# Zero products on TensorE in the head of a conditioned state-space block, and between the five pieces of its modulation's last part

## The chip, the core and the metric

The kernel runs on one core of one Trainium2 chip. The metric is the device time of one execution in microseconds (us), as the median of the runs; lower is better. TensorE's clock has two levels that matter here, 1.2 GHz (a granted clock of 0.50 in the profile) and 2.4 GHz (1.00).

## What is computed

Sixteen sequences of 256 steps and 256 features go through one block, each with a condition vector of 256 numbers:

```python
mod = t @ Wm + bm                      # 6 x 256 per sequence
shift_a, scale_a, gate_a, shift_ff, scale_ff, gate_ff = split(mod, 6)
y_mod = ln(y) * (1 + scale_a) + shift_a
a_y = s5(y_mod, ...)                   # Bu, complex scan over time, 2 Re(C x) + D u
y = y + gate_a * a_y
scale_c, shift_c = split(t @ Wc + bc, 2)
y_norm = ln(y) * (1 + scale_c) + shift_c
y_mod = y_norm * (1 + scale_ff) + shift_ff
h = gelu(y_mod @ W1 + b1)              # 256 -> 1024
return y + gate_ff * (h @ W2 + b2)     # 1024 -> 256
```

## The kernel before

The sixteen sequences go in eight groups of two (512 columns). Each engine has one instruction list in an order written out by hand, and semaphores tie the lists together. A large product is made of three fp32r products (`split_product`: low weights by high data, high by low, high by high), because each operand is split into a high part and a remainder.

For one group g the work on TensorE is: `turn_x` (transposes of the normalised rows `xn` into `ps_p`), `sum_drive` (the drive of the scan, 6 products of 256 columns for each sequence), `sum_states` (the output of the scan, 6 products of 256 columns for each sequence), `turn_y1` (transposes for the second layer norm's statistics), `turn_yn` (transposes of its result), and then `f1` and `f2`, the feed-forward part: 8 slices each, 6 products of 512 columns a slice. Groups overlap: while `f1` and `f2` of group g run, the scan of later groups is made on VectorE (DVE), ScalarE (ACT) and GpSimd (POOL).

Before the first `f1` there is a head, which has little TensorE work and long chains on the other engines. TensorE's list in it is, in this order: `modulate_scale`, `modulate_shift`, `modulate_gate` (8 fp32 products of 16 columns each, waiting for a piece of the matrix `wall`), `turn_x(0,0)`, `modulate_drive`, `turn_x(0,1)`, `sum_drive(0,0)` and `(0,1)`, `modulate_rest(0)` to `(4)` (5 pieces of 8 products of 16 columns, the rest of the modulation, which no one needs until `make_rest` on DVE), `sum_states(0,0)` and `(0,1)`, `turn_x(1,0)`, `turn_y1(0,0)`, `turn_x(1,1)`, `turn_y1(0,1)`, `sum_drive(1,0)` and `(1,1)`, `turn_yn(0,0)` and `(0,1)`, `sum_states(1,0)` and `(1,1)`, `turn_x(2,0)`, `turn_y1(1,0)`, and `f1(0,0)`.

The chain on the other engines that these steps stand in: DVE's constants and statistics, POOL's `normalise_x`, ACT's `high_u`, DVE's `low_u`, the rotation, the scan (L464), `back_cos` and `back_sin` (L469, L474, semaphore `rotated_back`), `make_state`, `high_state`, `low_state` (L492, semaphore `state_low`), then after `sum_states` DVE's `make_y1` (L500), and after `turn_y1` the statistics (`stats_of_y1`, L514, semaphore `stats_b_made`), POOL's `rstd_of_y1` (L321, semaphore `off_b_made`), ACT's `normalise_y1` (L848), `turn_yn`, `make_v`, `high_v`, and DVE's `low_v`, for which `f1(0,0)` waits. On TensorE, L973 to L975 are the three products of `split_product`, L1013, L1052 and L1062 the transposes of `turn_x`, `turn_y1` and `turn_yn`, L1069 the products of the modulation.

Of the kernel before, what the change touches and what calls it, by code (L numbers as in the profile page):

```python
# [5 lines left out]
F32 = mybir.dt.float32  # L6
# [5 lines left out]
P = 128  # L12
# [19 lines left out]
def cond_seq_kernel(nc, pk_in, bt_in, cab_in, wall_in, xr_in, xt_in, w1_in, w2_in, out):  # L32
# [4 lines left out]
    SEQ = 2  # L37
# [15 lines left out]
    with ExitStack() as ctx:  # L53
        def sb(name, shape, dt=F32):
            return ctx.enter_context(nc.sbuf_tensor(name, shape, dt))

        def sem(name):
            return ctx.enter_context(nc.semaphore(name))

        ps_h = ctx.enter_context(nc.psum_tensor("ps_h", [P, 2, GT], F32))  # L60
# [71 lines left out]
        hh, hl = sb("hh", [P, HS, GT], F32R), sb("hl", [P, HS, GT], F32R)  # L132
# [51 lines left out]
        scanned = sem("scanned")  # L184
        z_swapped = sem("z_swapped")
        rotated_back = sem("rotated_back")
# [7 lines left out]
        stats_b_made = sem("stats_b_made")  # L194
        var_b_made = sem("var_b_made")
        rstd_b_made = sem("rstd_b_made")
        off_b_made = sem("off_b_made")
# [7 lines left out]
        h_high = sem("h_high")  # L205
        h_low = sem("h_low")
        f2_done = sem("f2_done")
        out_made = sem("out_made")

        HIGH, LOW = slice(0, S), slice(S, P)  # L210
# [4 lines left out]
        def slot(s):  # L215
            return slice((s % SEQ) * L, (s % SEQ + 1) * L)

        def bank(ps, s, d):
            return ps[:, s % SEQ, d * L:(d + 1) * L]

        def drive_bank(s):

            return bank(ps_q if s < SEQ else ps_p, s, 0)
# [16 lines left out]
        def tile_of(i, j):  # L240
            return i * TS + j
# [155 lines left out]
        def _(dve):  # L397
# [183 lines left out]
            dve.memset(two_pi[LOW, :], -TWO_PI_BELOW).then_inc(vec_consts, 1)  # L581
            dve.memset(half_pi[:, :], HALF_PI).then_inc(vec_consts, 1)
            dve.memset(decay[:, L:L + 1], 0.0).then_inc(vec_consts, 1)
            dve.wait_ge(vec_consts, VEC_CONSTS)
            dve.wait_ge(pk_loaded, 16)
            step('rest', dve.tensor_scalar(c(1), vec(V_LS), E_REST, 1.0, ALU.mult, ALU.add))
# [384 lines left out]
        def _(pe):  # L971
            def split_product(dst, wh, wl, ah, al, start, stop):
                pe.matmul(dst, wl, ah, start=start, stop=False)  # L973
                pe.matmul(dst, wh, al, start=False, stop=False)  # L974
                return pe.matmul(dst, wh, ah, start=False, stop=stop)  # L975
# [41 lines left out]
            @of_group  # L1017
            def sum_drive(g, i):
                s = SEQ * g + i
                if s == 0:  # L1020
                    pe.wait_ge(b_low, 1)
                if g >= 1:
                    pe.wait_ge(e_made, s + 1)
                for kt in range(ND):
                    pe.wait_ge(u_low, ND * s + kt + 1)
                    last = split_product(drive_bank(s), bth[:, kt, :], btl[:, kt, :], uh[:, kt, slot(s)], ul[:, kt, slot(s)],
                                         kt == 0, kt == ND - 1)
                last.then_inc(bu_summed, 1)

            @of_group  # L1030
            def sum_states(g, i):
                s = SEQ * g + i
                if s == 0:
                    pe.wait_ge(c_low, 1)
                if g == 0:
                    pe.wait_ge(e_made, s + 1)
                pe.wait_ge(state_low, g + 1)
                for d in range(ND):
                    cs = slice(d * P, (d + 1) * P)
                    last = split_product(bank(ps_p, s, d), cth[:, cs], ctl[:, cs], state_h[:, slot(s)], state_l[:, slot(s)],  # L1040
                                         True, True)
                last.then_inc(a_summed, 1)
# [13 lines left out]
            @of_group  # L1056
            def turn_yn(g, i):
                s = SEQ * g + i
                pe.wait_ge(yn_made, s + 1)
                for d in range(ND):  # L1060
                    for j in range(TS):
                        last = pe.transpose(bank(ps_q, s, d)[:, j * P:(j + 1) * P],  # L1062
                                            yn[:, tile_of(i, j), d * P:(d + 1) * P], ident[:, :])
                last.then_inc(yn_turned, 1)

            def modulate(ps, a, b, at=0):
                for t in range(a, b):
                    for kt in range(ND):
                        last = pe.matmul(ps[:, at + (t - a) * NB:at + (t - a + 1) * NB], wall[:, t, kt, :], t_cols[:, kt, :],  # L1069
                                         start=(kt == 0), stop=(kt == ND - 1))  # L1070
                return last

            def modulate_scale():
                pe.wait_ge(pk_loaded, 16)
                pe.wait_ge(wall_loaded[0], 16)
                modulate(ps_h[:, 0, :], SCALE_A, SHIFT_A).then_inc(scale_summed, 1)

            def modulate_shift():
                pe.wait_ge(wall_loaded[1], 16)
                modulate(ps_h[:, 1, :], SHIFT_A, GATE_A).then_inc(shift_summed, 1)  # L1080

            def modulate_gate():
                pe.wait_ge(wall_loaded[2], 16)
                modulate(ps_ff[:, 1, :], GATE_A, SHIFT_F).then_inc(gate_summed, 1)
# [9 lines left out]
            def modulate_rest(i):  # L1094
                if i == 0:
                    pe.wait_ge(wall_loaded[3], 16)
                    pe.wait_ge(scale_made, 1)
                last = modulate(ps_h[:, 0, :], SHIFT_F + 2 * i, SHIFT_F + 2 * i + 2, 2 * i * NB)
                if i == 4:
                    last.then_inc(mod_summed, 1)  # L1100

            modulate_scale()
            modulate_shift()
            modulate_gate()
# [3 lines left out]
            sum_drive(0, 0)  # L1108
            sum_drive(0, 1)
            modulate_rest(0)  # L1110
            modulate_rest(1)
            modulate_rest(2)
            modulate_rest(3)
            modulate_rest(4)
            sum_states(0, 0)
            sum_states(0, 1)
            turn_x(1, 0)
# [2 lines left out]
            turn_y1(0, 1)  # L1120
            sum_drive(1, 0)
            sum_drive(1, 1)
            turn_yn(0, 0)
            turn_yn(0, 1)
            sum_states(1, 0)
            sum_states(1, 1)
# [98 lines left out]
```

## Time and profile before

| | us |
|---|---|
| median of 3 runs | 265.75 |
| lowest, highest | 264.99, 266.22 |
| the profiled execution's own time | 266.57 |
| its span, first to last instruction | 264.8 |
| TensorE busy | 243.9 (92%) |
| DVE, ACT, POOL busy | 191.3, 180.3, 88.0 |
| TensorE waits in the head: for `yn` | 7.2, in 2 |
| for `wall` by DMA | 6.2, in 2 |
| for `state_l`, for `skip` | 1.4, 1.4 |

A row of the timeline has start, duration, engine, line, operation, output and inputs, and in brackets the idle time before it with what ended it. A product's recorded duration is longer than its share of a dense stream, since products overlap; the distance between starts is what each one costs. The granted clock is written in full speeds: 0.50 is 1.2 GHz.

### The profile page before, as it was taken

How to read it: one execution, taken by the hardware profiler on the slowest of the kernel's cores; microseconds unless marked ns; L12 is line 12 of the kernel's file. 1: busy time of each engine (PE TensorE's matmuls, PEld its weight loads, DVE VectorE, ACT ScalarE, POOL GpSimd, SP SyncE). 2: the span in 40 equal slices, each digit the busy share in tenths (PEclk: the TensorE clock that was granted, in tenths of full speed). 3: DMA queues.
4: the chain of work that ended last, by engine and by line, in shares of the span. 5: the costliest groups of instructions: out<-in, count | busy, mean ns of one | idle time of the engine just before them, and what ended most of it. 6: DMA issues, size and time to landing. Idle time of an engine off the chain costs nothing.

```text
span 264.8 us, 3765 instructions
## 1 busy us (share of the span) xinstructions
PE 243.9 (92%) x1220; PEld 207.5 (78%) x1220; DVE 191.3 (72%) x460; ACT 180.3 (68%) x336; POOL 88.0 (33%) x139
## 2 busy tenths in 40 slices
PE   2898823999999999999999999999999999999993
PEld 2898823988888888888888888888888888887882
DVE  4889789796965997599848986798769865235322
ACT  3397168689849794979498857896589835667430
POOL 3629738730180309030911172025408201500000
PEclk9999995799999999999999999999999999999999
DMA  6999700410020001000020002000200020002002
GB/s 211 418 401 399 301 2 1 183 58 1 0 79 2 0 0 53 30 0 1 1 81 0 0 2 79 1 2 1 79 0 2 0 79 0 4 0 79 0 2 79
DMA packets 9299, 17.44 MB, mean 66 GB/s; under 512 B 832, under 2 KB 5056, under 8 KB 9152
## 3 DMA queue, kind: packets, MB, share of 16 engines
q1 hardware_dynamic: 8848, 16.78, 17.0%
q10 hardware_dynamic: 432, 0.43, 0.5%
q8 instruction: 10, 0.16, 0.3%
q14 instruction: 9, 0.07, 0.1%
HBM read 13.01 MB, written 4.19 MB: 65 GB/s over the span
## 4 chain that ended last, share of the span: by engine, by line
PE 86%; DVE 5%; ACT 2%; DMA 2%; issue 2%; POOL 1%; SPq 0%; DVEq 0%; POOLq 0%; ACTq 0%
PE ps_h L973 11%; PE ps_ff L973 11%; PE ps_h L975 11%; PE ps_ff L975 11%; PE ps_h L974 11%; PE ps_ff L974 11%; PE ps_p L1013 4%; PE ps_p L973 3%; PE ps_p L975 3%; PE ps_p L974 3%; PE ps_q L1062 3%; PE ps_q L1052 3%; DMA wall<-in_wall 2%; ACT yn L848 1%; PE ps_h L1069 1%
## 5 line engine op out<-in xcount | busy, mean ns | idle before, releaser
L795 ACT ACTIVATE h<-ps_h,pk 128x512 f32<-128x512 f32 x64 | 44.3, 692 | 49.0 <-PE ps_h L975 42.6
L527 DVE TENSOR_TENSOR hl<-h,hh 128x512 fp32r<-128x512 f32 x64 | 43.9, 687 | 25.0 <-ACT hh L796 24.8
L973 PE MATMUL ps_h<-vh,w1l 128*128 128x512 f32 x128 | 51.6, 403 | 0.0
L973 PE MATMUL ps_ff<-hh,w2l 128*128 128x512 f32 x128 | 51.5, 403 | 0.0
L975 PE MATMUL ps_h<-vh,w1h 128*128 128x512 f32 x128 | 50.2, 392 | 0.0
L975 PE MATMUL ps_ff<-hh,w2h 128*128 128x512 f32 x128 | 50.2, 392 | 0.0
L974 PE MATMUL ps_h<-vl,w1h 128*128 128x512 f32 x128 | 50.0, 390 | 0.0
L974 PE MATMUL ps_ff<-hl,w2h 128*128 128x512 f32 x128 | 49.9, 390 | 0.0
L796 ACT ACTIVATE hh<-ps_h,pk 128x512 fp32r<-128x512 f32 x64 | 43.9, 687 | 0.0
L314 POOL TENSOR_TENSOR var_b<-mv_b,ln_eps 128x4 f32<-128x4 f32 x8 | 1.9, 243 | 81.8 <-DVE mv_b L514 81.8
L975 PEld LDWEIGHTS ps_ff<-hh,w2h 128*128 128x128 f32 x128 | 24.0, 188 | 5.6
L975 PEld LDWEIGHTS ps_h<-vh,w1h 128*128 128x128 f32 x128 | 24.0, 188 | 5.6
L974 PEld LDWEIGHTS ps_ff<-hl,w2h 128*128 128x128 f32 x128 | 24.1, 188 | 4.6
L973 PEld LDWEIGHTS ps_h<-vh,w1l 128*128 128x128 f32 x128 | 24.1, 188 | 4.6 <-ACT hh L796 0.6
L973 PEld LDWEIGHTS ps_ff<-hh,w2l 128*128 128x128 f32 x128 | 24.1, 188 | 4.3
L974 PEld LDWEIGHTS ps_h<-vl,w1h 128*128 128x128 f32 x128 | 24.1, 188 | 4.2
L330 POOL TENSOR_SCALAR y<-y,gate_b 128x256 f32<-128x256 f32 x32 | 22.4, 710 | 0.0
L425 DVE SCALAR_TENSOR_TENSOR ul<-ps_p,mod,uh 128x256 fp32r<-128x256 f32 x32 | 13.9, 477 | 11.6 <-ACT uh L808 11.6
L308 POOL TENSOR_SCALAR xn<-xs,neg_a,rstd_a 128x256 f32<-128x256 f32 x32 | 22.1, 700 | 0.3
L536 DVE SCALAR_TENSOR_TENSOR y<-ps_ff,mod,y 128x256 f32<-128x256 f32 x32 | 13.3, 477 | 9.8 <-PE ps_ff L975 9.8
L295 POOL TENSOR_TENSOR var_a<-mv_a,ln_eps 128x4 f32<-128x4 f32 x8 | 2.5, 316 | 51.0 <-DVE mv_a L417 51.0
L808 ACT ACTIVATE uh<-ps_p,mod 128x256 fp32r<-128x256 f32 x32 | 13.5, 480 | 8.2 <-PE ps_p L1013 8.2
(145 smaller groups left out, 459.4 us busy)
## 6 DMA issues: line engine op xcount, KB each, us to landing
y<-in_xt SPq DMA_DIRECT2D x8, 512.0 KB, 10.6
out_y<-y SPq DMA_DIRECT2D x16, 256.0 KB, 2.5
xs<-in_xr SPq DMA_DIRECT2D x7, 512.0 KB, 12.3
wall<-in_wall SPq DMA_DIRECT2D x1, 1280.0 KB, 10.8
w<-in_w SPq DMA_DIRECT2D x2, 512.0 KB, 9.5
h<-in_w SPq DMA_DIRECT2D x2, 512.0 KB, 13.3
wall<-in_wall SPq DMA_DIRECT2D x3, 256.0 KB, 5.9
xs<-in_xr SPq DMA_DIRECT2D x2, 256.0 KB, 4.3
```

What stands on the lines that cost most here:

```text
L308: pool.tensor_scalar(xn[:, t, :], x_rows(s, j), neg_a[:, t:t + 1], rstd_a[:, t:t + 1], ALU.add, ALU.mult).then_inc(xn_made, 1)
L330: last = pool.tensor_scalar(y_cols(s, d), y_cols(s, d), of(gate_b2, d, s), 1.0, ALU.add, ALU.mult)
L425: dve.scalar_tensor_tensor(out=ul[:, d, slot(s)], in0=bank(ps_p, s, d), scalar=of(mod, SCALE_A + d, s), in1=uh[:, d, slot(s)].bitcast(F32) ...
L527: dve.tensor_tensor(hl[:, f % HS, :], h[:, f % HS, :], hh[:, f % HS, :].bitcast(F32), ALU.subtract)\
L536: last = dve.scalar_tensor_tensor(out=y_cols(s, d), in0=ps_ff[:, d, slot(s)], scalar=of(mod, GATE_F + d, s), in1=y_cols(s, d), op0=ALU.mul ...
L795: act.activation(h[:, f % HS, :], ps_h[:, f % 2, :], ACT.Gelu_apprx_tanh, bias=vec(V_B1 + f))
L796: act.activation(hh[:, f % HS, :], ps_h[:, f % 2, :], ACT.Gelu_apprx_tanh, bias=vec(V_B1 + f))\
L808: last = act.activation(uh[:, d, slot(s)], bank(ps_p, s, d), ACT.Copy, scale=of(mod, SCALE_A + d, s))
L973: pe.matmul(dst, wl, ah, start=start, stop=False)
L974: pe.matmul(dst, wh, al, start=False, stop=False)
L975: return pe.matmul(dst, wh, ah, start=False, stop=stop)
L1013: last = pe.transpose(bank(ps_p, s, d)[:, j * P:(j + 1) * P], xn[:, tile_of(i, j), d * P:(d + 1) * P], ident[:, :])
```

## The change

A block of 512 columns of `hh` is set to zero on DVE at the start. `keep_busy(n)` issues n products of that block by itself (128x128 weights, 512 columns, fp32r) into `ps_h[:, 1, :]`, whose contents nothing reads. Twelve go ahead of `modulate_scale`, two behind each piece of `modulate_rest`, and more with waits ahead of `sum_states(0,0)`, ahead of `turn_yn(0,0)` and between it and `turn_yn(0,1)`. In all 12 + 10 + 12 + 16 + 6 = 56 products. Nothing else moves.

```diff
+        zeros_made = sem("zeros_made")
...
             dve.memset(decay[:, L:L + 1], 0.0).then_inc(vec_consts, 1)
+            dve.memset(hh[:, 0, :].bitcast(F32), 0.0).then_inc(zeros_made, 1)
             dve.wait_ge(vec_consts, VEC_CONSTS)
...
+            def keep_busy(n):
+
+                for _ in range(n):
+                    pe.matmul(ps_h[:, 1, :], hh[:, 0, 0:P], hh[:, 0, :], start=True, stop=True)
...
+            pe.wait_ge(zeros_made, 1)
+            keep_busy(12)
             modulate_scale()
             modulate_shift()
             modulate_gate()
...
             sum_drive(0, 0)
             sum_drive(0, 1)
             modulate_rest(0)
+            keep_busy(2)
             modulate_rest(1)
+            keep_busy(2)
             modulate_rest(2)
+            keep_busy(2)
             modulate_rest(3)
+            keep_busy(2)
             modulate_rest(4)
+            keep_busy(2)
+            pe.wait_ge(scanned, 1)
+            keep_busy(6)
+            pe.wait_ge(rotated_back, 2)
+            keep_busy(6)
             sum_states(0, 0)
             sum_states(0, 1)
...
             sum_drive(1, 0)
             sum_drive(1, 1)
+            keep_busy(6)
+            pe.wait_ge(stats_b_made, SEQ)
+            keep_busy(6)
+            pe.wait_ge(off_b_made, 1)
+            keep_busy(4)
             turn_yn(0, 0)
+            keep_busy(6)
             turn_yn(0, 1)
```

## Rows read from the trace of the kernel before

**Rows 1.** The page: span, and granted clock in 40 slices of 6.6 us

```profile
span 264.8 us, 3765 instructions
...
PEclk9999995799999999999999999999999999999999
```

**Rows 2.** Windows: start:end and length, busy time (instructions) by engine, granted clock, DMA

```profile
17.24:25.79 8.55, 8.55 (x41) 8.44 (x40) 8.45 (x19) 7.19 (x15) 7.33 (x7) 1.00 1.04 399
...
34.50:36.60 2.10, 1.95 (x12) 1.54 (x12) 1.95 (x7) 1.55 (x4) 0.00 (x0) 1.00 0.00 0
36.60:39.20 2.60, 0.00 (x0) 0.00 (x0) 2.02 (x8) 1.33 (x3) 1.42 (x3) 1.00 0.00 0
39.30:49.50 10.20, 5.79 (x26) 5.28 (x27) 9.35 (x18) 7.44 (x15) 9.32 (x11) 0.50 0.00 1
49.60:60.00 10.40, 10.40 (x57) 8.83 (x56) 8.48 (x21) 8.41 (x17) 3.93 (x7) 1.00 0.40 153
```

**Rows 3.** TensorE's timeline, the modulation and the first transposes

```profile
5.26 1.86 PE L1069 MATMUL ps_h<-pk,wall 128*128 128x16 f32 x8 [5.26 <-DMA wall<-in_wall]
8.02 1.89 PE L1069 MATMUL ps_h<-pk,wall 128*128 128x16 f32 x8 [0.90 <-DMA wall<-in_wall]
...
11.66 1.09 PE L1013 MATMUL ps_p<-ident,xn 128*128 128x128 f32 x4
...
17.24 8.55 PE L1069 MATMUL ps_h<-pk,wall 128*128 128x16 f32 x40
```

**Rows 4.** TensorE's timeline, the first states and the second drive

```profile
27.22 0.55 PE L973 MATMUL ps_p<-state_h,ctl 128*128 128x256 f32 x1 [1.43 <-DVE state_l L492]
27.57 0.42 PE L974 MATMUL ps_p<-state_l,cth 128*128 128x256 f32 x1
...
29.71 0.41 PE L975 MATMUL ps_p<-state_h,cth 128*128 128x256 f32 x1
...
32.51 0.60 PE L1052 MATMUL ps_q<-ident,y 128*128 128x128 f32 x4
34.51 0.39 PE L973 MATMUL ps_p<-uh,btl 128*128 128x256 f32 x1 [1.40 <-ACT skip L820]
34.74 0.28 PE L974 MATMUL ps_p<-ul,bth 128*128 128x256 f32 x1
...
35.21 0.28 PE L975 MATMUL ps_p<-uh,bth 128*128 128x256 f32 x1
```

**Rows 5.** TensorE's timeline, the waits for yn and the first feed-forward products

```profile
41.05 1.11 PE L1062 MATMUL ps_q<-ident,yn 128*128 128x128 f32 x4 [4.51 <-ACT yn L848]
44.82 1.12 PE L1062 MATMUL ps_q<-ident,yn 128*128 128x128 f32 x4 [2.66 <-ACT yn L848]
...
49.73 0.48 PE L973 MATMUL ps_h<-vh,w1l 128*128 128x512 f32 x1
...
50.28 0.40 PE L975 MATMUL ps_h<-vh,w1h 128*128 128x512 f32 x1
...
50.98 0.40 PE L975 MATMUL ps_h<-vh,w1h 128*128 128x512 f32 x1
```

**Rows 6.** DVE's timeline: first wait, end of the state, end of the statistics

```profile
3.98 0.15 DVE L586 TENSOR_SCALAR sc<-pk 128x1 f32<-128x1 f32 x1 [2.58 <-DMA pk<-in_pk]
...
26.39 0.69 DVE L492 TENSOR_TENSOR state_l<-state,state_h 128x512 fp32r<-128x512 f32 x1
...
37.32 0.25 DVE L514 BATCH_NORM_AGGREGATE mv_b<-stats_b 128x2 f32<-128x6 f32 x2
```

**Rows 7.** POOL's timeline: the first normalised rows, and the offset of y1

```profile
10.24 2.38 POOL L308 TENSOR_SCALAR xn<-xs,neg_a,rstd_a 128x256 f32<-128x256 f32 x4
...
39.23 0.72 POOL L321 TENSOR_TENSOR off_b<-neg_b,rstd_b 128x4 f32<-128x4 f32 x1
```

**Rows 8.** The page, DMA issues: size, median us from issue to landing

```profile
wall<-in_wall SPq DMA_DIRECT2D x1, 1280.0 KB, 10.8
...
wall<-in_wall SPq DMA_DIRECT2D x3, 256.0 KB, 5.9
```

## The prediction

> **What bounds the kernel now.** I read the page first, for the shares, then the windows with the granted clock, then TensorE's timeline with the waits, then the other engines in the head. From 49.6 us on TensorE has no gap [rows 2]: three products of 512 columns take 50.98 - 50.28 = 0.70 us, 0.233 each [rows 5]. What reaches `f1(0,0)` earlier than 49.73 comes off the end one for one. Before that TensorE waits for chains on the other engines, and most of the head runs at half clock. The granted clock says so only for 39.30 to 49.50 (0.50) [rows 2]; for the first 32 us it says 1.00 [rows 1, 2], but the distances between starts deny it. Ten products of 256 columns take 29.71 - 27.57 = 2.14, 0.214 each; the same form later takes (35.21 - 34.74)/4 = 0.117 [rows 4]. 256 columns at 1.2 GHz are 0.213 us, so the head is at 1.2 GHz up to some point near 32.5, where four transposes fall to 0.60 from 1.09 [rows 3, 4]. Three readings about the clock matter for what follows. It did not rise while the 40 products of 16 columns filled TensorE's record completely for 8.55 us [rows 2, 3]. It rose after 5 us of full-width products and transposes [rows 4]. It stayed at 2.4 GHz over an emptiness of 1.40 us [rows 4] and was down by 39.30, after some 2.7 us without a product [rows 2].
>
> **The change, part by part.** *The zero block.* No row shows a set of 128x512. It lies between nothing and the 0.69 us of a DVE operation of that size [rows 6]; DVE then sits idle for 2.58 us until 3.98 in any case, so it costs the path nothing, and if that cover were gone, at most 0.7. The fillers start at about 2.0.
>
> *Twelve at the start.* A filler has the form of an `f1` product: 0.233 at full clock, and at half clock twice the 256-column distance, 0.43 (the rows hold no half-clock product of 512, so this is from the nearest form). Twelve end at 4.8 if the clock were up at once, at 7.2 if it never rises; with a rise on the way I take 6.4. The first modulation piece started at 5.26 and took 1.86 [rows 3]. Behind the fillers it ends at 7.3 if the clock is full, at 9.1 if half. The second waits for its DMA until 8.02 [rows 3, 8], so the first case hides the fillers and the second puts 1.0 us on the path. Behind that: the shift and gate pieces, back to back, end at 11.7 now; at full clock, by the transposes' 1.09 to 0.60 and less, they take half, and end at 9.8. Then `turn_x(0,0)` waits for two of four tiles on POOL (10.24 plus 2 x 0.6 = 11.45) and `turn_x(0,1)` for all (12.62) [rows 7]. Now `turn_x(0,0)` starts at 11.66 [rows 3], so the head gains only what the transposes and the little products between them give, 1.1 us at ACT's second `high_u`; with DVE's and ACT's order kept, 0.9 us of it arrives at `low_state`: its end moves from 27.1 [rows 6] to 26.2.
>
> *Two behind each piece.* 40 small products at half clock take 8.55, 0.214 each [rows 3]; with ten fillers, 8.55 + 10 x 0.43 = 12.85. At full clock it is 4.3 (half, from the transposes of the same weight size) + 2.3 = 6.6. They start near 16 (the last piece of `wall` lands at 4.73 + 10.8 = 15.5 [rows 8]) and end at 22.6, well ahead of 26.2: hidden, with 3.6 us to spare. At half clock they are not, which is the first rival.
>
> *Six and six ahead of `sum_states`.* Both sets of six take 1.4 at full clock; the second waits for `rotated_back` (about 23.7) and ends at 25.1, 1.1 before the state. Hidden.
>
> *What full clock gives behind it.* `sum_states` 12 x (0.214 - 0.117) = 1.2 us, of which DVE's `make_y1` sees all; the transposes of `turn_x(1,0)` and `(1,1)` some 0.45 each. `sum_drive(1,0)`, now 34.51 [rows 4], comes 2.1 earlier for that, 3.0 in all. From there to 39.30 the clock was full already.
>
> *Sixteen ahead of `turn_yn(0,0)`.* `stats_b_made` comes at 37.57 - 3.1 = 34.5 [rows 6], after the six before it (TensorE ends `sum_drive` at 36.6 - 3.3 = 33.3 [rows 2], plus 1.4 is 34.7: 0.2 late, harmless). The next six end at 36.1, before `off_b` at 39.95 - 3.1 = 36.85 [rows 7]. The last four take 0.93; `yn` needs 1.0 on ACT from there. Queued behind them is `turn_yn(0,0)`, for which ACT's `make_v` waits later in its list, so even 0.5 us late would be hidden. The six between the two `turn_yn` take 1.4 of a wait of 2.66 [rows 5]: hidden at full clock, and at half (2.6) just so.
>
> *And behind that,* where 39.30 to 49.50 was at half clock: `turn_yn(0,1)` 1.12 to about 0.6, the six products of `sum_states(1,0)` 0.6, and the transposes of `turn_x(2,0)` and `turn_y1(1,0)` 0.65. Sum 1.75.
>
> **Sum:** 0.9 + 2.1 + 1.8 = 4.8 us at `f1(0,0)`. What is late next there is POOL's `low_w2(3)`, on which the first gelu waits; it moves by 3.1 and eats slack, not time of TensorE. For executions where the first twelve end late I take off 0.2: 4.6. Against the profiled execution's 266.57 that is 261.97. The median of the runs stands 0.82 under that execution, so 261.2.
>
> **A rule weighed.** The fp32 weight load of the transposes is recorded with shorter times once the clock is full, and four transposes went from 1.09 to 0.60 us [rows 3, 4]. The Trainium skill, "TensorE: Matmul & The Clock Gate", section "LDWEIGHTS (loading the stationary operand)", has the load's time go by 1.2 GHz with no second form for the full clock. By that the modulation's pieces, bound by their loads, would not become shorter. The trace speaks against it here.
>
> **The rivals.** (1) *The clock is not up when the five pieces start.* Between the twelve fillers (end 6.4) and `sum_drive` (13.5) TensorE has only 24 products of 16 columns, two sets of transposes and waits of up to 1.6 us. For: full occupation by such small products did not raise the clock in 8.55 us [rows 2], so they may not keep it either. Against: the one fall shown came after 2.7 us with nothing at all, and 1.40 us did no harm [rows 2, 4]. Its price: the pieces end at 17.24 + 12.85 = 30.1 instead of 25.8. Both waits are then long satisfied and the twelve fillers follow, 2.8 to 5.1 us, say 3.9: `sum_states` starts at 34.0, 6.8 later than 27.22. Full clock behind it still gives 2.1 + 1.8 = 3.9. Net +2.9: 266.57 + 2.9 - 0.82 = 268.6, slower. The point from which it decides: `sum_states` is late once the pieces with their fillers end later than 27.2 less the time of the twelve.
>
> (2) *The clock is up at 16 us and falls among the pieces,* since each has twice as long in small products as in fillers. Two pieces at full clock (to 18.9), three at half (7.7, to 26.6) and twelve fillers, some 4.4: 31.0, 3.8 late, against 3.9 back: no change, 265.7.
>
> (3) *Zero products do not raise the clock,* so that only their time remains. Then the state products start at 35.2 at half clock, and the sixteen and six are late as well by some 3: about 8 + 3 = 11, 277. Nothing in the profile has zero operands; the columns stream all the same.
>
> (4) *The small products do not get shorter with the clock* (the rule above), at full clock otherwise: pieces 8.55 + 2.3 = 10.9 from 16.2 to 27.1, and the fillers 2.8: 29.9, +2.7 on `sum_states`, less 3.9 and some of the head: -1.5, 264.3.
>
> **How the numbers follow.** Forecast 0.50; (1) 0.33; (2) 0.12; (3) 0.03; (4) 0.02. The likeliest is 261.2, its own range 260.4 (the head gains all 1.1 and the chain 4.2) to 262.4 (the first twelve put 1.0 on the path). To hold 8 in 10 the range must reach rival (1) with its dearer end, the twelve fillers nearly all at half clock (+1.2): 260.4 to 269.6. A measurement of this kernel tells about 0.5%, 1.3 us, from no change. Faster: the forecast, (4), and a sixth of (2): 0.54. Same: most of (2), 0.08. Slower: (1), (3) and the rest, 0.38.
>
> **What would show it.** In the profile after: starts of fillers 0.43 apart at first and 0.22 to 0.23 later, and where that changes; eight small products at 1.7 (rival 1) or 0.9 us in the pieces; `sum_states(0,0)` at 26.3 and bound by `state_l` (forecast) or at 31 to 35 with no wait (rivals 1, 2); `f1(0,0)` at about 45 or at 52 to 53; the gapless part behind it of unchanged length, 215 us from `f1(0,0)` to the end. If that part changes length, or `f1(0,0)` waits for POOL or a DMA, the whole working is wrong, not one term.

## The result and the profile after

| | before | changed |
|---|---|---|
| median, us | 265.75 | 269.98 (268.13 to 270.35, 4 runs) |
| the profiled execution | 266.57 | 269.84 |
| its span | 264.8 | 268.0 |

The ratio is 1.0125 (95% interval 1.0093 to 1.0158): slower by 1.25%, where the forecast was 261.2 and faster. The median is 0.4 us above the range's upper end of 269.6. The quotient of the two medians, 1.016, is larger than the ratio; where the two differ, here and below, the ratio with its interval is the better figure. A ratio is taken over the executions within 1.5% of the fastest one of their kernel, so in e4, e6, e7, e8, e10 and e12 below it leaves out executions that the medians hold. Executions of one kernel differ here by 1.2 us (the kernel before, in its three) to 10.5 us (e12). Part of the reason shows where the same kernel was profiled twice (the change and e9): the clock's steps fell at another place of the kernel.

The page's span and granted clock of the changed kernel, and windows of the stretches in which its clock was up, at half, and up again (columns as in [rows 2]):

```profile
span 268.0 us, 3878 instructions
...
PEclk9855699999999999999999999999999999999999
```

```profile
8.00:11.30 3.30, 2.36 (x21) 2.26 (x21) 3.26 (x19) 0.97 (x2) 3.00 (x6) 1.00 1.04 412
11.40:31.80 20.40, 20.36 (x79) 18.55 (x80) 15.21 (x44) 11.82 (x24) 10.90 (x16) 0.50 1.00 391
31.90:53.00 21.10, 16.18 (x98) 12.83 (x97) 17.32 (x42) 13.05 (x27) 12.73 (x15) 1.00 0.01 2
```

The clock came up just ahead of 8, was down again by 11.4, and came back only behind 31.8. Ahead of 8 the windows would say 1.00 too, as in [rows 1]; the first twelve products deny it in TensorE's timeline, 5.28 us from 2.00 to 7.28, 0.44 each (a product of 512 columns takes 0.233 at full clock, [rows 5]):

```profile
2.00 5.49 PE L1071 MATMUL ps_h<-hh 128*128 128x512 f32 x12 [2.00 <-DVE hh L585]
7.28 2.18 PE L1076 MATMUL ps_h<-pk,wall 128*128 128x16 f32 x16
9.31 1.04 PE L1076 MATMUL ps_ff<-pk,wall 128*128 128x16 f32 x8
11.44 1.09 PE L1015 MATMUL ps_p<-ident,xn 128*128 128x128 f32 x4 [1.08 <-POOL xn L309]
...
17.03 1.72 PE L1076 MATMUL ps_h<-pk,wall 128*128 128x16 f32 x8
18.59 1.20 PE L1071 MATMUL ps_h<-hh 128*128 128x512 f32 x2
19.59 1.72 PE L1076 MATMUL ps_h<-pk,wall 128*128 128x16 f32 x8
...
28.83 4.87 PE L1071 MATMUL ps_h<-hh 128*128 128x512 f32 x14
33.53 0.28 PE L975 MATMUL ps_p<-state_h,ctl 128*128 128x256 f32 x1
...
39.08 0.38 PE L975 MATMUL ps_p<-uh,btl 128*128 128x256 f32 x1 [1.59 <-ACT skip L822]
...
53.03 0.47 PE L975 MATMUL ps_h<-vh,w1l 128*128 128x512 f32 x1
```

Against [rows 3 to 5] the reader sees four things. The full clock was spent on the modulation's first parts (8 small products in 1.04 instead of 1.87 us), and then TensorE waited 1.08 us for POOL; the clock fell near the end of that wait. A piece with its two fillers takes 19.59 - 17.03 = 2.56 us; without 8 small products at 0.214 [rows 3] that leaves 0.85 for the two, 0.427 for each filler at half clock. `sum_states` has lost its wait for `state_l` (1.43 in [rows 4]) and starts at 33.53 instead of 27.22. And `f1(0,0)` starts at 53.03 instead of 49.73; from there to the end it is 215.0 us in both. DVE's timeline has the state ready at nearly its old time (26.17 + 0.69 = 26.86, before 27.08) and the idle time that the lateness made:

```profile
1.46 0.48 DVE L585 MEMSET hh<- 128x512 f32 x1
...
26.17 0.69 DVE L493 TENSOR_TENSOR state_l<-state,state_h 128x512 fp32r<-128x512 f32 x1
...
34.52 1.66 DVE L501 SCALAR_TENSOR_TENSOR y<-ps_p,mod,y 128x256 f32<-128x256 f32 x4 [5.17 <-PE ps_p L977]
```

The chain of work that ended last now runs along TensorE from `turn_x(0,0)` to `sum_states`, over pieces and fillers alike:

```profile
17.23 1.52 PE ps_h L1076 x8
18.75 1.04 PE ps_h L1071 x2
...
28.99 4.71 PE ps_h L1071 x14
```

Between the two profiled executions: `sum_states` +6.3 us; from it to `sum_drive(1,0)` 5.55 instead of 7.29, -1.7; from there to `f1(0,0)` 13.95 instead of 15.22, -1.3; the rest 0. Sum +3.3; the two executions differ by 269.84 - 266.57 = 3.3, their spans by 3.2.

### The profile page after: what moved, and what is told of

Same layout as the page of the kernel before. It is cut to its first block, busy times and chain, and to the rows that moved or that the text cites. A ratio compares the mean times of both kernels' runs of the same rounds, so it can differ in the third digit from the quotient of the medians.

```text
span 268.0 us, 3878 instructions
## 1 busy us (share of the span) xinstructions
PE 255.5 (95%) x1276; PEld 214.7 (80%) x1276; DVE 191.8 (72%) x461; ACT 180.5 (67%) x336; POOL 88.8 (33%) x139
## 3 DMA queue, kind: packets, MB, share of 16 engines
HBM read 13.01 MB, written 4.19 MB: 64 GB/s over the span
## 4 chain that ended last, share of the span: by engine, by line
PE 88%; DVE 5%; DMA 2%; POOL 1%; issue 1%; ACT 1%; SPq 0%; DVEq 0%
PE ps_h L975 11%; PE ps_ff L975 11%; PE ps_h L977 11%; PE ps_ff L977 11%; PE ps_ff L976 11%; PE ps_h L976 11%; PE ps_h L1071 3%; PE ps_h L1076 3%; PE ps_p L1015 3%; PE ps_p L975 2%; PE ps_p L977 2%; PE ps_q L1064 2%; PE ps_q L1054 2%; PE ps_p L976 2%; DMA xs<-in_xr 2%
## 5 line engine op out<-in xcount | busy, mean ns | idle before, releaser
L1071 PE MATMUL ps_h<-hh 128*128 128x512 f32 x56 | 21.0, 527 | 2.7 <-DVE hh L585 2.0
L309 POOL TENSOR_SCALAR xn<-xs,neg_a,rstd_a 128x256 f32<-128x256 f32 x32 | 22.8, 722 | 0.3
## 6 DMA issues: line engine op xcount, KB each, us to landing
wall<-in_wall SPq DMA_DIRECT2D x1, 1280.0 KB, 10.5
```

The costliest lines, as they stand in the source:

```text
L309: pool.tensor_scalar(xn[:, t, :], x_rows(s, j), neg_a[:, t:t + 1], rstd_a[:, t:t + 1], ALU.add, ALU.mult).then_inc(xn_made, 1)
L1071: pe.matmul(ps_h[:, 1, :], hh[:, 0, 0:P], hh[:, 0, :], start=True, stop=True)
```

## The experiments

Theory A: the clock is lost between the first twelve products and the five pieces; so the ten among the pieces and the twelve behind run mostly at half clock and push `sum_states` past the state. The rivals put the loss on the first twelve, on the waits, or on a clock that falls even from full among the pieces. All kernels but e9 differ from the changed kernel as their diff says. The table has the medians, with the kernel before on the same chip (266.24 for the first four, 266.21 for the next, 265.48 for the last), and starts from each one's profiled execution.

| run | median | ratio to before (95%) | `sum_states` | `f1(0,0)` |
|---|---|---|---|---|
| e1 no fill in the pieces | 265.71 | 0.9972 (0.9936 to 1.0008) | 31.05 | 50.54 |
| e2 first twelve only | 265.78 | 0.9977 (0.9953 to 1.0001) | 26.72 | 48.41 |
| e3 second wait only | 265.63 | 0.9986 (0.9961 to 1.0012) | 26.57 | 47.26 |
| e4 bridged head | 266.49 | 0.9946 (0.9889 to 1.0003) | 27.00 | 46.55 |
| e5 eight before the pieces | 264.51 | 0.9928 (0.9895 to 0.9961) | 27.69 | 48.05 |
| e6 eight, bare pieces | 265.13 | 0.9949 (0.9910 to 0.9988) | 27.20 | 46.68 |
| e7 none before the states | 267.17 | 1.0004 (0.9958 to 1.0051) | 30.80 | 51.04 |
| e8 pieces moved | 266.67 | 1.0007 (0.9977 to 1.0037) | 27.94 | 49.94 |
| e9 the change again | 268.58 | 1.0112 (1.0056 to 1.0168) | 31.18 | 50.68 |
| e10 six before the pieces | 263.85 | 0.9932 (0.9906 to 0.9959) | 29.77 | 50.29 |
| e11 no first twelve | 268.82 | 1.0116 (1.0073 to 1.0159) | 35.47 | 54.96 |
| e12 four behind each piece | 273.44 | none given | 37.05 | 56.53 |

**e1, nothing among the pieces.**

```diff
             modulate_rest(0)
-            keep_busy(2)
             modulate_rest(1)
-            keep_busy(2)
...
             modulate_rest(4)
-            keep_busy(2)
```

> The changed kernel without the ten products among the five pieces; all other zero products stay. Theory A (the ten run at half clock, do not raise it, and are paid in full on the way to the state products): the pieces end at about 25.6 us, ten times 0.427 = 4.3 us earlier; the twelve behind them then start 3.2 to 4.3 us earlier, sum_states(0,0) at about 29.5 to 30.5 instead of 33.5, and the median falls to 265.5 to 267. Theory B (the ten are what brings the clock up in time, and the first twelve or the waits are the loss): without them the clock rises later, sum_states is no earlier than 32, the median stays at 269 or above.

Measured: 265.71, ratio 0.9972, against 1.0125 with the ten. In its timeline the 40 small products at half clock end where the twelve begin, and the states follow at 31.05:

```profile
18.23 8.55 PE L1076 MATMUL ps_h<-pk,wall 128*128 128x16 f32 x40
26.62 4.59 PE L1071 MATMUL ps_h<-hh 128*128 128x512 f32 x12
```

`sum_states` was expected at 29.5 to 30.5, so 31.05 is a miss. In this execution the second modulation part waited longer for `wall` (it started at 8.94, [rows 3] has 8.02), and the pieces started at 18.23, 1.2 us later than in the changed kernel (17.03). The terms close: 33.53 - 4.27 for the ten + 1.20 for the late start + 0.58 because the twelve now ran at half clock for longer (4.43 instead of 3.85) = 31.04. Theory B, that the ten bring the clock up in time, falls. Taking the ten away gives back 0.0153 of the time (1.0125 to 0.9972), 4.1 us, against 10 x 0.427 = 4.3: the whole loss and a little more. The profiled executions show only 2.5 us of it at `f1(0,0)` (50.54 against 53.03). That one is among the slower of e1's ten: four took 264.0 to 264.3, six 265.4 to 267.6, and none of the four was profiled.

**e2, the first twelve alone.** The ten, the six and six, and the sixteen and six are gone, with their waits.

```diff
             pe.wait_ge(zeros_made, 1)
             keep_busy(12)
             modulate_scale()
...
-            pe.wait_ge(scanned, 1)
-            keep_busy(6)
-            pe.wait_ge(rotated_back, 2)
-            keep_busy(6)
```

> Only the zero block and the first twelve products are kept. Theory A: they raise the clock for one stretch of about 3.4 us around the modulation's first parts, at 8 to 11.4 us, where POOL's normalised rows set the pace; nothing is gained and nothing lost: 265.5 to 266 in the median, the first piece of modulate_rest at 17.0 to 17.3. Theory B: they put up to 1 us on the path and the clock history they leave is harmful: 266.7 or above.

Measured: no loss, 265.78 as expected. The windows of its profile tell the clock's history in the head:

```profile
7.00:10.30 3.30, 2.88 (x26) 2.74 (x24) 3.23 (x19) 0.63 (x1) 2.27 (x4) 1.00 1.03 405
10.40:17.10 6.70, 5.94 (x27) 5.47 (x27) 5.73 (x28) 5.11 (x11) 1.69 (x3) 0.50 1.02 419
17.20:20.60 3.40, 3.40 (x32) 3.40 (x32) 3.33 (x10) 3.28 (x7) 2.64 (x4) 1.00 1.03 396
20.70:30.80 10.10, 5.58 (x27) 5.38 (x27) 8.59 (x16) 3.95 (x8) 8.01 (x11) 0.50 1.04 396
```

What the twelve raise is lost behind 10.3, though TensorE's record up to there is 87% busy (2.88 of 3.30). TensorE had then been idle for 0.5 us, since 9.87. In this execution the clock came up again behind 17.1, after the drive's full-width products. It was down again behind 20.6, while the small products still filled TensorE's record completely.

**e3, the second wait alone,** the sixteen and six around `turn_yn`; the first twelve, the ten, and the six and six are gone.

```diff
-            keep_busy(12)
             modulate_scale()
...
             keep_busy(6)
             pe.wait_ge(stats_b_made, SEQ)
```

> Only the zero block and the sixteen and six products around turn_yn(0,0) are kept. Theory A (each of these is hidden and holds the clock from the rise near 32.5 on): no fall at 39.3, f1(0,0) 1.8 us earlier, at about 48.0, and the median at 264.0 (263.6 to 264.4). Theory B (the products there delay turn_yn, which lies on the path): the clock is up but nothing comes off, 265.5 to 266.5.

```profile
20.70:30.60 9.90, 5.37 (x26) 5.18 (x26) 8.39 (x16) 3.91 (x8) 7.81 (x11) 0.50 1.04 398
31.00:47.20 16.20, 11.80 (x69) 9.00 (x68) 15.05 (x36) 12.48 (x26) 11.45 (x14) 1.00 0.02 8
```

The mechanism is as theory A has it: once up, the clock no longer falls in the wait for `yn`, where e2's kernel is at half from 37.7 to 47.9 like [rows 2]. From `sum_drive(1,0)` to `f1(0,0)` it takes 13.97 us, e2's takes 14.93, and the kernel before 15.22. The gain is 1.0 to 1.3 us, not 1.8, and the median cannot show it (-0.14%, interval on both sides of 1). The median was expected at 263.6 to 264.4; 265.63 lies in theory B's range. The profiled execution is the fastest of ten, so what the twenty-two products are worth over all executions is open.

**e4, a head without a hole.**

```diff
             modulate_scale()
+            keep_busy(2, ps_q)
             modulate_shift()
+            keep_busy(2, ps_q)
             modulate_gate()
+            keep_busy(4, ps_q)
             turn_x(0, 0)
             modulate_drive()
+            keep_busy(2, ps_q)
             turn_x(0, 1)
+            keep_busy(2, ps_q)
             sum_drive(0, 0)
```

> The changed kernel with twelve more zero products between the first modulation parts, the transposes and the first drive (2, 2, 4, 2 and 2, into a bank of ps_q that is free there). Theory A (the forecast failed only because the clock was lost between the first twelve and the pieces): if the clock rises at about 8 us it stays up through 16 us and through the five pieces, eight small products in a piece take 0.9 us, sum_states(0,0) waits for state_l at about 26.5, and the median is 261 to 262.5. Theory C (the clock does not survive the pieces even when it is up at their start, the prediction's second rival): the first pieces are short, later ones long, sum_states at 29 to 31, 265 to 267. Where the clock comes up late, the extra products cost up to 2.5 us on the way to the first drive, and all fall back to 269 or more.

```profile
8.20:26.00 17.80, 17.54 (x118) 15.50 (x118) 16.62 (x59) 12.90 (x25) 11.71 (x14) 1.00 1.02 403
26.00:46.50 20.50, 14.74 (x90) 11.60 (x90) 18.95 (x46) 13.01 (x27) 14.93 (x21) 1.00 0.29 109
```

```profile
12.23 0.60 PE L1015 MATMUL ps_p<-ident,xn 128*128 128x128 f32 x4
...
16.50 0.96 PE L1076 MATMUL ps_h<-pk,wall 128*128 128x16 f32 x8
17.30 0.71 PE L1071 MATMUL ps_h<-hh 128*128 128x512 f32 x2
17.85 0.96 PE L1076 MATMUL ps_h<-pk,wall 128*128 128x16 f32 x8
...
22.72 3.46 PE L1071 MATMUL ps_h<-hh 128*128 128x512 f32 x14
27.00 0.36 PE L975 MATMUL ps_p<-state_h,ctl 128*128 128x256 f32 x1 [0.82 <-DVE state_l L493]
```

(`ps_q` is the bank that the products write; `keep_busy` takes it as an argument there.) This is the forecast's world, in the execution that was profiled: clock up from 8 on, a piece with two fillers in 1.35 us, the pieces done by 22.7, `sum_states` waiting for the state again, 263.37 us. With the same 56 products and twelve more it stands 3.2 us under the profiled execution of the kernel before, where the change stands 3.3 over it, and under the fastest (265.04) of the 26 executions of the kernel before on its chip. So in the profiled executions the clock in the pieces goes with the sign. It doesn't hold in every execution: the five took 263.37, 264.02, 266.49, 267.44 and 268.45, and the twelve extra products delay `turn_x(0,0)` by 0.6 us (12.23 against 11.66 in [rows 3]). Over all five the quotient of the medians is 1.001, not 0.9946, and the 261 to 262.5 expected was reached by none. As a remedy it is unclear.

**e5 and e6, the fillers between the first drive and the pieces.** e5 has no first twelve, eight products ahead of the pieces, the ten kept, the six and six gone. e6 is the same with the ten gone and the six and six kept.

```diff
-            keep_busy(12)
             modulate_scale()
...
             sum_drive(0, 1)
+            keep_busy(8)
             modulate_rest(0)
```

> Of the changed kernel: no twelve at the start, eight zero products between the first drive and the pieces instead, two behind each piece kept, none ahead of the state products, the sixteen and six kept. Theory A (all hangs on the clock at the start of the pieces; full-width work from 13.9 us on raises it by 20 us at the latest, and the two behind each piece then hold it): a piece with its two fillers takes 1.35 us, the pieces end at 26 to 27.2, sum_states waits little and runs at full clock, f1(0,0) at 45.8 to 46.5, median 262 to 263.2. Theory C (the clock rises but falls again among the pieces): a piece goes back to 2.56 us, sum_states at 28.5 to 31, median 264.5 to 267.

> As the one before, but nothing among the pieces and the six and six ahead of the state products kept. Theory A (the pieces alone do not hold a clock that is up): it falls within them, 40 small products take 5 to 7.5 us instead of 4.4, the twelve behind run partly at half clock, sum_states at 27.5 to 30, median 263.5 to 266. Theory D (any product holds the clock once it is up, so fillers among the pieces are needless): the pieces take 4.4 us, sum_states at 27, median 262 to 263.

From e5's windows and timeline:

```profile
19.80:26.50 6.70, 6.70 (x51) 6.21 (x50) 6.63 (x11) 5.28 (x11) 6.45 (x5) 1.00 1.03 396
26.60:29.90 3.30, 3.30 (x15) 2.99 (x15) 2.18 (x6) 0.00 (x0) 1.45 (x7) 0.50 1.03 396
```

```profile
17.50 3.04 PE L1071 MATMUL ps_h<-hh 128*128 128x512 f32 x8
20.39 0.96 PE L1076 MATMUL ps_h<-pk,wall 128*128 128x16 f32 x8
```

e5 is faster than the kernel before, by 0.7%; the median of 264.51 is above the 262 to 263.2 expected, at the lower edge of theory C's range. The clock came up among the eight (2.89 us to the first piece, where eight at half clock would take 3.4), held for nearly all of the pieces, and was down again over their end and most of the first states. From e6's timeline:

```profile
18.40 4.53 PE L1076 MATMUL ps_h<-pk,wall 128*128 128x16 f32 x40
22.78 4.58 PE L1071 MATMUL ps_h<-hh 128*128 128x512 f32 x12
```

e6 went theory D's way in the profile and theory A's in the median (265.13). Its 40 bare products took 22.78 - 18.40 = 4.38 us, all at full clock, and the clock fell behind them instead (0.53 from 23.50 to 26.60). The execution profiled lost nothing by it, since the twelve there still ended at 27.2; it is the third fastest of ten, and the slower ones are unexplained. So that the two behind each piece hold the clock is not shown: here it held as long without them, and the ratios of e5 and e6 overlap.

**e7, none ahead of the states.**

```diff
             keep_busy(2)
-            pe.wait_ge(scanned, 1)
-            keep_busy(6)
-            pe.wait_ge(rotated_back, 2)
-            keep_busy(6)
             sum_states(0, 0)
```

> The changed kernel without the six and six ahead of the state products; the ten among the pieces stay. Theory A: the pieces end at 29.8 as before (28.83 plus two fillers at half clock, 0.85), sum_states starts there, 3.7 us earlier than at 33.5, but at half clock for a part of its run, so it gives back 1 to 1.5: f1(0,0) at 50 to 51, median 266.5 to 267.8. Theory B (the twelve are what brings the clock up for all that follows, so without them the later parts are slow too): median 269 or above.

```profile
30.80 0.41 PE L975 MATMUL ps_p<-state_h,ctl 128*128 128x256 f32 x1
```

Measured 267.17, ratio 1.0004. The median is within theory A's numbers; `sum_states` stands at 30.80, at half clock, 1.0 us later than the 29.8 expected, because the pieces started at 18.00 instead of 17.03 (`wall` was late here too). Against the change the ratio is 1.2% or 3.2 us less, net of the clock that the twelve raise for what follows. Seven of the ten executions took 267.1 to 268.1, among them the profiled one, and three 264.0 to 264.4. So either set without the other, the ten (this run) or the twelve (e1), leaves the time about where it was; both in a row, at half clock, are the loss.

**e8, the pieces elsewhere.** Two pieces behind `turn_y1(0,1)`, three behind `sum_drive(1,1)`, ten zero products in their old place. No twelve at the start, and 1, 1 and 2 zero products among the last three pieces in place of the six and six ahead of the wait for `off_b`.

```diff
             make_drive(1)
+            make_rest()
             scan(1)
...
             rstd_of_y1(0)
+            make_modulation()
             add_last_bias(0, 0)
```

> The five pieces leave the stretch between the first drive and the state products: two go behind turn_y1(0,1), three behind sum_drive(1,1), with DVE's make_rest behind make_drive(1) and POOL's make_modulation behind rstd_of_y1(0). In their old place stand ten zero products, and the six and six. No twelve at the start. Theory A: the clock is up by 21 us, sum_states(0,0) waits for state_l alone and starts at 26.6 to 27.2 at full clock, f1(0,0) at 45.8 to 46.8, median 262 to 263. Theory E (what the pieces do for mod is needed earlier than I think, and POOL and make_v become late): f1(0,0) above 47.5, with idle time on ACT ahead of v, 264 or more.

```profile
49.09 0.66 PE L1015 MATMUL ps_p<-ident,xn 128*128 128x128 f32 x4 [1.91 <-POOL xn L309]
```

Theory E. The clock was up from 17.1 to 50 (1.00 in that window), but TensorE then waited for POOL, which `make_modulation` now holds up from 39.66 to 43.1 on its way to the rows of the third group. The states stood at 27.94 and waited for `state_l`, which DVE made in 1.63 us from 26.17 instead of 0.69. At that time POOL ran `low_w2` (25.82 to 30.6), which in the changed kernel comes only at 31.04; that the one slowed the other was not tried. A full clock and no gain. (One execution took 275.59 and is unexplained.)

**e9 to e12, on one chip.** e9 is the changed kernel unaltered.

> The changed kernel once more, unaltered, beside the next three on one chip. Theory A: the clock is up for a stretch of some 3.4 us around the first modulation parts, then at half until 30 to 33; pieces of 2.56 us; sum_states at 33 to 34; 3.5 to 4.5 us over the kernel before, 269.5 to 270.5.

```profile
6.90:10.20 3.30, 2.82 (x26) 2.68 (x24) 3.23 (x19) 0.64 (x2) 2.04 (x4) 0.97 1.02 402
...
17.30:20.50 3.20, 3.20 (x25) 3.04 (x25) 3.13 (x10) 3.16 (x7) 2.40 (x4) 0.96 1.04 402
20.80:30.70 9.90, 9.90 (x32) 8.43 (x32) 6.69 (x11) 3.75 (x7) 7.81 (x12) 0.51 1.04 398
```

```profile
16.88 0.96 PE L1076 MATMUL ps_h<-pk,wall 128*128 128x16 f32 x8
17.69 0.70 PE L1071 MATMUL ps_h<-hh 128*128 128x512 f32 x2
...
24.08 1.72 PE L1076 MATMUL ps_h<-pk,wall 128*128 128x16 f32 x8
25.64 5.71 PE L1071 MATMUL ps_h<-hh 128*128 128x512 f32 x14
```

The ratio is 1.0112, near the 1.0125 of before; the median of 268.58 is below the 269.5 to 270.5 expected, and inside the prediction's range. This execution (267.58) went the way of the prediction's second rival: the clock came up behind the drive, just ahead of the first piece, and it fell within the third. `sum_states` came at 31.18, 4.0 later than before.

```diff
+            keep_busy(6)
             modulate_rest(0)
...
-            pe.wait_ge(scanned, 1)
-            keep_busy(6)
             pe.wait_ge(rotated_back, 2)
-            keep_busy(6)
+            keep_busy(1)
```

> The eight ahead of the pieces become six, and a single zero product stands ahead of the state products; otherwise as the run with eight. Theory A: the clock is up by the start of the pieces in most executions, and the pieces end 0.4 to 0.9 us earlier than with eight: median 263.3 to 264.5. Where six are too few, the pieces run at half clock in part, and the median is 265 or more.

e10 has the best median, 263.85, as expected, with e5's ratio. Both keep the sixteen and six, which alone (e3) gave 0.9986, so some 0.5% of their gain is left for the fillers at the pieces. Its profiled execution was its slowest, 267.16: the clock fell there at about 23, within the third piece. The others lie between 263.0 and 265.2.

e11 takes only the first twelve from the change:

```diff
-            keep_busy(12)
             modulate_scale()
```

> The changed kernel without the first twelve products, all others kept. Theory A (what the twelve raise is lost before it is of use, and they are done in time for the modulation): the same as the changed kernel within 0.5 us, pieces at half clock, 269.3 to 270.5. Theory B (the twelve delay the head and are part of the loss): 0.7 to 1.2 us less, 268.5 to 269.2. Theory F (the piece of clock they give does help): 0.5 us or more above the changed kernel.

1.0116 against e9's 1.0112: no effect of the first twelve is seen, where each interval is about 0.5% to either side. The median (268.82) is below theory A's range, as e9's is; theory B's gain of 0.7 us or more against the changed kernel did not come. (Its profiled execution, at 271.88, had `wall` 1.2 us late.)

e12 doubles the ten:

```diff
             modulate_rest(0)
-            keep_busy(2)
+            keep_busy(4)
```

> The changed kernel with four instead of two zero products behind each piece. Theory A: where the clock stays at half, a piece with its four takes 3.41 us and all ten more cost 4.3: sum_states at 37.5, less what the clock gives back if it comes up among the pieces, then a piece takes 1.8; median 271 to 274 at half throughout, 267 to 270 where the clock comes up among them. Theory G (the ten two-by-two were not what made sum_states late): no change beyond 0.5 us.

```profile
2.00 4.36 PE L1071 MATMUL ps_h<-hh 128*128 128x512 f32 x12 [2.00 <-DVE hh L585]
6.19 0.96 PE L1076 MATMUL ps_h<-pk,wall 128*128 128x16 f32 x8
...
17.61 2.05 PE L1071 MATMUL ps_h<-hh 128*128 128x512 f32 x4
19.47 1.72 PE L1076 MATMUL ps_h<-pk,wall 128*128 128x16 f32 x8
```

Three executions took 273.4 to 275.5, and the profiled one of them has pieces of 22.88 - 19.47 = 3.41 us at half clock; the median is 3.0% over the kernel before, and 4.9 us over e9's, for ten more fillers. The fourth took 264.98. It was not profiled, but its granted clock over the whole span was 0.986, that of the three 0.949 to 0.955. This fits the two faces of these fillers: with the clock down each costs 0.427 us of the path, with it up they are hidden (e4).

## Why the prediction failed, point by point

**What bounds the kernel.** Right: 215 us from `f1(0,0)` to the end in every profile named above, one for one. Right too that the head ran at half clock where the granted clock said 1.00.

**The step that failed** is the condition under the forecast, "at full clock it is 4.3 + 2.3 = 6.6", for pieces "near 16": I let the twelve at the start hand a full clock to the pieces. The runs put in its place: the twelve run at half clock to their end (7.28, I had 6.4), the clock is up for some 3.3 us on the modulation's first parts, and is down by 11.4, 10.4 and 10.1 (the change, e2, e9). The late end is not what failed. In e12 the twelve ended at 6.19, and the clock was up until 11.7, but the pieces ran at half clock all the same. In all six profiles that have the twelve and nothing between the modulation's parts (the change, e1, e2, e7, e9, e12) it was down between 8.9 and 11.8, ahead of the first drive. In four of them the pieces then ran wholly at half clock; in e2 and e9 the clock came up again behind the drive. My argument against rival 1 was that the one fall on record had come after 2.7 us with nothing. That was the wrong reading of one case. In e2 TensorE's record was 87% busy over 7.00 to 10.30 and the clock was down at 10.40; in the change, e2 and e9 it fell 1.0, 0.5 and 0.3 us into the wait for POOL. A row of the kernel before, 8.55 us of small products that did not raise it, stood on the other side and should have outweighed it: 0.33 for rival 1 against 0.50 was the wrong way round.

**The forecast's own sum** was too large as well. In e4's profile, where the condition is met, `f1(0,0)` comes 3.2 us earlier (46.55 against 49.73), not 4.8. The head gives 0.2 (`sum_states` at 27.00 instead of 27.22, with twelve more fillers ahead of it) where I had 0.9, and what follows gives 3.0 where I had 3.9.

**Rival 1's own sum** was near: +2.9 against +3.3 in the profile. Its terms: the pieces' end at 30.1 (measured 28.83 + 0.85 = 29.7), the twelve 3.9 (3.9, to 33.53), `sum_states` 6.8 late (6.3), given back 3.9 (3.0). The given-back term was oversized. Of 2.1 behind the states 1.7 came, of 1.8 around `turn_yn` 1.3, the same in e4 (27.00 to 46.55 is 19.55; the change has 19.50). The transposes and products do become shorter as costed, but DVE sets the pace once it need not wait: its waits for `sum_states` shrank from 2.1 us to 0.4 in e4, and there was no more to take.

**The range** ended at 269.6 with that oversized gift in it. It was also added up wrongly: rival 1's 268.6 and 1.2 are 269.8. With 3.0 in place of 3.9 it would have reached 270.7 and held the 269.98. By so little the range was missed by chance (e9's median is inside); the sign was not. The rest of the miss is a comparison of one execution with a median: the profiled one stood 0.82 over the median before, and 0.14 under it after.

**Rivals 2 to 4.** The second occurs, in e9's profile, as a case of the same kernel. The third is refuted: in e12 the twelve took 4.19 us (2.00 to 6.19), where twelve at half clock take 5.1, so the clock came up while nothing but zero products had run on TensorE. The fourth as well: 8 small products go from 1.87 to 1.04 us, against the rule of the Trainium skill that was weighed ("TensorE: Matmul & The Clock Gate", section "LDWEIGHTS (loading the stationary operand)"); the trace does not agree with it.

**The other terms held:** the zero block took 0.48 us on DVE at 1.46, hidden; the sixteen and six were hidden (the first `yn` is made at 45.57 and `turn_yn` starts at 45.62, and the wait for `yn` behind the last six is still 1.7 us); a filler at half clock costs 0.427 (I had 0.43).

## What to carry to other kernels

A product that is there to hold the clock costs nearly double (0.427 us instead of 0.233) in the state that it is meant to prevent, and is free only where it ends before TensorE's next wait does. So ask first what the clock is at the place where they stand. Here the better place was behind the drive's full-width work (e5 and e10, 0.7% faster than before, part of it from the fillers around `turn_yn`) rather than ahead of a stretch that loses the clock. Where a wait ends on another engine's schedule, as that for the state at 26.9 us, fillers must be done before that even at half clock, or they should not be there.

## What was not expected of the hardware

TensorE's record can be full and the clock falls all the same: in e2 32 fp32 products of 16 columns filled 17.20 to 20.60 at 1.00, more of them followed without a gap, and from 20.70 on it was at 0.50. In e6 40 such products ran through at full clock (4.38 us). And the clock's steps aren't tied to the program: in the change's two profiles it came up ahead of the pieces in one (e9) and stayed down in the other, which moved `sum_states` from 33.53 to 31.18 and the time by 2.3 us. What sets the place of the steps was not tried.
